# First attention of a sandwich kernel: two heads in each group of 32 rows, eight PSUM banks taken by turns, and new orders of work

**Profile.** One profiled execution on the slowest core, in us unless ns is written; L12 is line 12 of the kernel. 1 busy time (PEld: TensorE's weight loads), 2 busy tenths in 40 slices (PEclk: granted clock), 3 DMA queues, 4 the chain that ended last, 5 costly groups with the idle time before them and its releaser, 6 DMA issues.

```text
span 3589.5 us, 112465 instructions
## 1 busy us (share of the span) xinstructions
PE 3380.1 (94%) x43110; PEld 2173.7 (61%) x43110; DVE 2978.7 (83%) x3208; ACT 2104.3 (59%) x3357; POOL 2441.1 (68%) x2590
## 2 busy tenths in 40 slices
PE   7999968999999999999999999999999999999985
PEld 4566635666666666666666666666666666666653
DVE  5566667888899888888898988888888888889874
ACT  3455545666665666666665665666566666666652
POOL 0000047788888778887888878888777888778861
PEclk8999989999999999999999999999999999999997
DMA  2000001111111111211111111111111112111111
GB/s 69 0 0 0 1 1 35 35 33 29 52 35 41 35 33 34 53 45 29 33 32 48 47 41 35 27 32 50 45 38 33 33 35 53 38 35 31 33 35 35
DMA packets 92809, 121.06 MB, mean 34 GB/s; under 512 B 24896, under 2 KB 43072, under 8 KB 92480
## 3 DMA queue, kind: packets, MB, share of 16 engines
q1 hardware_dynamic: 81680, 102.71, 11.4%
q10 hardware_dynamic: 10800, 13.87, 1.4%
HBM read 20.01 MB, written 2.10 MB: 6 GB/s over the span
## 4 chain that ended last, share of the span: by engine, by line
PE 53%; DVE 16%; issue 9%; ACT 4%; SPq 2%; POOL 2%; DMA 1%; DVEq 0%; ACTq 0%; POOLq 0%
PE quad L623 15%; PE bank L716 8%; PE wide L658 6%; PE bank L673 6%; PE quad L636 5%; PE wide L696 4%; PE bank L771 3%; DVE area_d L1665 3%; DVE area_d L1649 3%; DVE sumsq L1640 3%; PE quad L757 3%; PE wide L698 2%; DVE row_max L1672 2%; ACT L1198 1%; PE wide L651 1%
## 5 line engine op out<-in xcount | busy, mean ns | idle before, releaser
L1341 POOL TENSOR_TENSOR area_d<-area_d 128x1024 f32<-128x1024 f32 x384 | 907.8, 2364 | 112.3 <-DVE area_d L1649 99.6
L1350 POOL TENSOR_TENSOR area_d<-area_d,rnorm 128x1024 f32<-128x1024 f32 x384 | 745.5, 1942 | 31.1
L623 PE MATMUL quad<-w_qkv_sb,shifted 128*128 128x512 f32 x1536 | 738.7, 604 | 17.2 <-ACT v_odd L1052 8.0
L673 PEld LDWEIGHTS bank<-ident_f,area_d 128*128 128x128 f32 x3072 | 360.5, 141 | 285.0 <-issue 205.8
L1016 ACT ACTIVATE squares<-quad 128x1024 f32<-128x1024 f32 x384 | 393.0, 1024 | 234.6 <-PE quad L623 234.5
L1649 DVE TENSOR_TENSOR area_d<-quad,table 128x1024 f32<-128x1024 f32 x384 | 467.4, 1217 | 54.5 <-ACT squares L1016 46.1
L1665 DVE TENSOR_TENSOR area_d<-quad,table 128x1024 f32<-128x1024 f32 x384 | 467.2, 1217 | 46.8 <-ACT squares L1016 44.4
L673 PE MATMUL bank<-ident_f,area_d 128*128 128x128 f32 x3072 | 477.7, 278 | 13.8 <-POOL area_d L1350 6.3
L1640 DVE TENSOR_REDUCE sumsq<-squares 128x16 f32<-128x1024 f32 x384 | 460.1, 1209 | 0.0
L1045 ACT ACTIVATE area_c<-bank 128x512 f32<-128x512 f32 x384 | 226.6, 590 | 332.6 <-PE bank L673 332.5
L623 PEld LDWEIGHTS quad<-w_qkv_sb,shifted 128*128 128x128 f32 x1536 | 272.5, 193 | 242.9 <-issue 215.0
(11 more groups left out here) (138 smaller groups left out, 5669.0 us busy)
## 6 DMA issues: line engine op xcount, KB each, us to landing
band<-area_c SPq DMA_DIRECT2D x1440, 64.0 KB
w_qkv_sb<-in_w_qkv ACTq DMA_DIRECT2D x15, 512.0 KB, 3.8
w_o_sb<-in_w_o ACTq DMA_DIRECT2D x5, 512.0 KB, 4.9
resid<-in_x SPq DMA_DIRECT2D x4, 512.0 KB, 5.8
result<-resid SPq DMA_DIRECT2D x4, 512.0 KB, 3.2
w_sb<-in_w ACTq DMA_DIRECT2D x5, 341.0 KB
w_qkv_sb<-in_w_qkv SPq DMA_DIRECT2D x3, 512.0 KB, 6.8
w_sb<-in_w ACTq DMA_DIRECT2D x5, 192.0 KB, 2.5
```

What stands on the lines that cost most here:

```text
L623: last = mm(unit_ps[u % 2][:, i * CHUNK:(i + 1) * CHUNK], shifted[odd][:, tile * P:(tile + 1) * P], w_qkv_sb[:, at:at + CHUNK], start=True ...
L673: last = mm(turn_ps[:, i * P:(i + 1) * P], rotated[:, u, at:at + P], ident_f[:, :], start=True, stop=True, is_transpose=True)
L1341: tt(rotated[:, u, :], rotated[:, u, :], by_sin[:, u % 2, :], ALU.add).then_inc(rotation_done, 1)
L1350: tt(unit, unit, rnorm[:, tile, side, :].unsqueeze(2).broadcast_to([P, HEADS, HEAD_DIM]), ALU.mult)\
```

**Old kernel.**

- median of 3 runs: 3599.26 us
- profiled execution: 3591.34 us, span 3589.5 us
- mean granted TensorE clock: 0.978
- PE busy: 3380.1 us (94%)
- DVE busy: 2978.7 us (83%)
- POOL busy: 2441.1 us (68%)
- ACT busy: 2104.3 us (59%)

**Task.**

```python
# x: (16, 256, 128) f32; LN = layernorm without scale and shift, eps 1e-5
def first_attention(x, W_down, tokeys, toqueries, tovalues, W_unify, b_unify):  # 16 heads of 8
    xd = (x @ W_down).reshape(b, t, 16, 8)
    keys    = einsum('bthk,hik->bthi', xd, tokeys) * 8 ** -0.25
    queries = einsum('bthk,hik->bthi', xd, toqueries) * 8 ** -0.25
    values  = einsum('bthk,hik->bthi', xd, tovalues)
    attn = softmax(einsum('bqhs,bkhs->bhqk', queries, keys), -1)
    out = einsum('bhqk,bkhs->bqhs', attn, values).reshape(b, t, 128)
    return out @ W_unify + b_unify

x = x + LN(first_attention(LN(x), ...))
y = LN(x)
for i in range(6):                      # not touched by the change
    y = local_attention_layer(shift_tokens(y), ...) + y     # 16 heads of 64, windows of 32
    y = gated_ffn_layer(shift_tokens(y), ...) + y
return x + LN(y)
```

**Modification.** Two heads now share 32 partitions, 16 each, so that queries stand in two sets and keys in four blocks of their own; a block's keys are copied with a scale of zero on the other head's rows. There are two projections of queries and keys for a sequence, two turns of the maxima and two additions of them. Keys' products are made for four heads at once, into all four banks of `rest`, and the exponentials follow in two halves. Queries, keys and the turned input have two buffers each, by even and odd sequences. All eight banks are handed out by turns to the small products, and each engine's order in a step is new. Of the layernorm ahead of it, three of four parts are squared on VectorE and no longer on ScalarE.

```diff
-        qk_w = area_e[:, 8 * P:16 * P].rearrange("p (s g n) -> p s g n", s=2, g=A_GROUPS)
+        qk_w = area_e[:, 8 * P:12 * P].rearrange("p (s g n) -> p s g n", s=2, g=A_SETS)
...
-        a_s_ps = bank[0:4]
-        a_st_ps = wide_half
-        a_o_ps = bank[4]
-        a_m_ps = bank[5]
+        lane = bank[0:4] + [rest[:, i * CHUNK:(i + 1) * CHUNK] for i in range(4)]
+        a_xt_at, a_v_at = lane[0][:, 0:TOKENS], lane[6][:, 0:TOKENS]
+        a_q_at = [lane[0][:, 0:TOKENS], lane[0][:, 0:TOKENS]]
+        a_k_at = [lane[0][:, TOKENS:2 * TOKENS], lane[0][:, TOKENS:2 * TOKENS]]
+        a_max_at = [lane[6][:, 0:TOKENS], lane[6][:, 0:TOKENS]]
+        a_mix_at = [lane[4][:, 0:TOKENS], lane[3][:, 0:TOKENS], lane[5][:, 0:TOKENS], lane[5][:, 0:TOKENS]]
+        a_ot_at = [lane[4], lane[2]]
+        a_on_at, a_y_at, seq_at = lane[7][:, 0:TOKENS], lane[1][:, 0:TOKENS], lane[5][:, 0:TOKENS]
...
+                mm(a_q_at[g], qk_w[:, 0, g, :], a_xt[odd], start=True, stop=True)
+                mm(a_k_at[g], qk_w[:, 1, g, :], a_xt[odd], start=True, stop=True).then_inc(a_qk_ps, 1)
...
-            def a_keys(n, place, g, pair):
-                pe.wait_ge(a_lowered, nth(n, A_GROUPS, g))
...
-                for kb in range(TILES):
-                    for i in range(2):
-                        j = 2 * pair + i
-                        rows = slice(j * A_ROWS, (j + 1) * A_ROWS)
-                        last = mm(a_st_ps[i][:, kb * TOKENS:(kb + 1) * TOKENS], a_qk[rows, 1, g, kb * P:(kb + 1) * P],
-                                  a_qk[rows, 0, g, :], start=True, stop=True)
+            def a_keys(n, place, odd, u):
+                if u == 0:
+                    pe.wait_ge(a_lowered, nth(n, A_SETS, 0))
...
                 for kb in range(TILES):
                     for j in range(A_PER_GROUP):
+                        rows = slice(j * A_ROWS, (j + 1) * A_ROWS)
+                        last = mm(rest[:, j * CHUNK + kb * TOKENS:j * CHUNK + (kb + 1) * TOKENS],
+                                  a_k[odd][rows, u, kb * P:(kb + 1) * P], a_q[odd][rows, u // 2, :], start=True, stop=True)
...
+            def a_step(seq, odd, place=None):      # TensorE's order; on[...] conditions cut
+                    a_turn_x(*at[0])
+                    a_mix(*at[2], 3)
+                    a_project_v(*at[1])
+                    a_scores(*at[1], 3)
+                    a_keys(*at[1], 1)
+                    a_project(*at[0], 0)
+                    a_turn_out(*at[2], 1)
+                    a_mix(*at[1], 0)
+                    a_turn_max(*at[1], 1)
+                    a_scores(*at[0], 0)
+                    a_keys(*at[1], 2)
+                    a_project(*at[0], 1)
+                    a_mix(*at[1], 1)
+                    a_keys(*at[1], 3)
+                    a_scores(*at[0], 1)
+                    turn_normed_seq(*at[3])
+                    a_turn_out(*at[1], 0)
+                    a_turn_normed(*at[2])
+                    a_mix(*at[1], 2)
+                    a_turn_max(*at[0], 0)
+                    a_scores(*at[0], 2)
+                    a_keys(*at[0], 0)
+                    a_unify(*at[2])
...
+            def a_take_k(n, place, odd, u):
...
+                av(a_k[odd][:, u, :], a_k_at[u // 2], ACT.Identity, bias=key_rows[:, u % 2, 1:2],
+                   scale=key_rows[:, u % 2, 0:1]).then_inc(a_k_sb, 1)
...
+            def a_step(seq, odd, place=None):      # VectorE's order; on[...] conditions cut
+                    a_scale_x(*at[0])
+                    a_maxima(*at[1], 2, 1)
+                    a_add_bias(*at[3])
+                    centre_seq(*at[3], 0)
+                    a_take_v(*at[1])
+                    a_maxima(*at[1], 3, 0)
+                    a_maxima(*at[1], 3, 1)
+                    variance_seq(*at[3], 0)
+                    a_divide(*at[2], 1)
+                    add_normed_seq(*at[3])
+                    a_lower(*at[1], 1)
+                    centre_seq(*at[3], 1)
+                    a_maxima(*at[0], 0, 0)
+                    a_maxima(*at[0], 0, 1)
+                    variance_seq(*at[3], 1)
+                    scale_seq(*at[3])
+                    a_maxima(*at[0], 1, 0)
+                    a_maxima(*at[0], 1, 1)
+                    a_divide(*at[1], 0)
+                    a_lower(*at[0], 0)
+                    a_maxima(*at[0], 2, 0)
...
             def ln_input(c):
...
+                tt(ln_sq[:, rows, :], ln_xc[:, rows, :], ln_xc[:, rows, :], ALU.mult).then_inc(ln_squared, 1)
```

More of the change, by code:

```diff
@@ L168, in build @@
         side = A_GROUPS * TOKENS
[L169 to L172, removed]
+        a_q = [flat[:, i * 2 * TOKENS:(i + 1) * 2 * TOKENS].rearrange("p (g n) -> p g n", g=A_SETS) for i in range(2)]
+        a_k = [flat[:, (i + 1) * side:(i + 2) * side].rearrange("p (g n) -> p g n", g=A_GROUPS) for i in range(2)]
+        a_v = flat[:, 3 * side:4 * side].rearrange("p (t h r) -> p t h r", t=TILES, h=A_HEADS)
+        a_os = area_d[:, 8 * CHUNK:10 * CHUNK].rearrange("p (g n) -> p g n", g=A_GROUPS)
+        a_nmax = sb("a_nmax", [P, A_SETS, TILES, P])
         a_inv = sb("a_inv", [P, 2, TILES, A_HEADS // 2])
@@ L177, in build @@
         quad = ctx.enter_context(nc.psum_tensor("quad", [P, 4 * CHUNK], f32))
+        rest = ctx.enter_context(nc.psum_tensor("rest", [P, 4 * CHUNK], f32))
         bank = [quad[:, i * CHUNK:(i + 1) * CHUNK] for i in range(4)]
-        bank += [ctx.enter_context(nc.psum_tensor(f"bank{i}", [P, CHUNK], f32)) for i in range(4, 6)]
-        wide = ctx.enter_context(nc.psum_tensor("wide", [P, 2 * CHUNK], f32))
+        bank += [rest[:, i * CHUNK:(i + 1) * CHUNK] for i in range(2, 4)]
+        wide = rest[:, 0:2 * CHUNK]
         proj = bank[0:2]
@@ L381, in a_fold_weights, with a_turn_x, a_project @@
             def a_fold_weights():
[L383 to L390, removed]
+                mm(rest[:, 0:CHUNK], w_down_sb[:, :], qk_pad_sb[:, :, :, :].rearrange("p s g n -> p (s g n)"), start=True,
+                   stop=True).then_inc(a_w_ps, 1)
+                mm(rest[:, CHUNK:CHUNK + P], w_down_sb[:, :], v_block_sb[:, :], start=True, stop=True).then_inc(a_w_ps, 1)
+                pe.wait_ge(a_w_sb, 2)
+            def a_turn_x(n, place, odd):
                 pe.wait_ge(a_x_ready, nth(n, 1, 0))
                 if place != 0:
-                    pe.wait_ge(a_k_sb, nth(n - 1, A_GROUPS, A_GROUPS - 1))
+                    pe.wait_ge(a_maxed, nth(n - 1, A_BLOCKS, 4))
                 for t in range(TILES):
-                    last = mm(a_m_ps[:, t * P:(t + 1) * P], a_x[:, t, :], ident_f[:, :], start=True, stop=True,
+                    last = mm(a_xt_at[:, t * P:(t + 1) * P], a_x[:, t, :], ident_f[:, :], start=True, stop=True,
                               is_transpose=True)
                 last.then_inc(a_xt_ps, 1)
-            def a_project(n, place, g):
+            def a_project(n, place, odd, g):
                 if g == 0:
@@ L424, in a_scores @@
                         rows = slice(j * A_ROWS, (j + 1) * A_ROWS)
[L425 to L440, removed]
+                        last = mm(quad[:, j * CHUNK + t * TOKENS:j * CHUNK + (t + 1) * TOKENS],
+                                  a_q[odd][rows, u // 2, t * P:(t + 1) * P], a_k[odd][rows, u, :], start=True, stop=True)
@@ L441, in a_turn_max @@
+                last.then_inc(a_scored, 1)
+            def a_turn_max(n, place, odd, g):
+                if g == 0:
+                    pe.wait_ge(a_maxed, nth(n, A_BLOCKS, 3))
+                    if place != 0:
+                        pe.wait_ge(a_exped, nth(n - 1, A_BLOCKS, 7))
+                elif g == 1:
+                    pe.wait_ge(a_maxed, nth(n, A_BLOCKS, 7))
+                    pe.wait_ge(a_exped, nth(n, A_BLOCKS, 3))
                 for t in range(TILES):
-                    last = mm(a_m_ps[:, t * P:(t + 1) * P], a_nmax[:, t, :], ident_f[:, :], start=True, stop=True,
-                              is_transpose=True)
+                    last = mm(a_max_at[g][:, t * P:(t + 1) * P], a_nmax[:, g, t, :], ident_f[:, :], start=True,
+                              stop=True, is_transpose=True)
@@ L477, in a_mix @@
-                if g > 0:
-                    pe.wait_ge(a_o_sb, nth(n, A_GROUPS, g - 1))
+                        pe.wait_ge(a_o_sb, nth(n - 1, A_GROUPS, 3))
+                elif u == 2:
+                    pe.wait_ge(a_lowered, nth(n, A_SETS, 1))
+                    pe.wait_ge(a_o_sb, nth(n, A_GROUPS, 0))
+                    pe.wait_ge(a_exped, nth(n, A_BLOCKS, 3))
+                elif u == 3:
+                    pe.wait_ge(a_lowered, nth(n, A_SETS, 1))
+                    pe.wait_ge(a_exped, nth(n, A_BLOCKS, 5))
@@ new lines, in a_keys, with a_mix @@
+                last.then_inc(a_keyed, 1)
+            def a_mix(n, place, odd, u):
+                if u == 0:
+                    pe.wait_ge(a_exped, nth(n, A_BLOCKS, 2))
+                    pe.wait_ge(a_v_sb, nth(n, 1, 0))
+                elif u == 1:
```

(170 more changed lines are left out.)

389 lines of the change are left out of this document (142 added, 247 removed).

**Predicted.** The prediction took the first attention to become bound by the exchange of banks between engines, no longer by TensorE: 5.7 us saved on 14 to 15 sequences, about 82 us, less 7, giving 3524 us, from 3488 to 3590.

**Effect.** The kernel now needs 1.7% less time.

The kernel after takes 3530.69 us (median of 4 runs, 3526.88 to 3531.57), the kernel before on the same chip 3595.44 us: a ratio of 0.9826, 95% interval 0.9807 to 0.9844, or 64.7 us less.

A forecast was written before the change was run, and what follows sets the result against it.

The forecast's parts named there:

- TensorE sets the pace before the change: First attention, steady stretch 180 to 225 us: TensorE busy 41.7 of 45 us, about 24.7 of 26.7 us a sequence.
- four heads abreast halve the keys' products: First attention: four keys' products of four heads replace eight of two, about 4.4 us less a sequence.
- a period of 21 us follows: First attention: a sequence takes 21 us in place of 26.7, saving 5.7 us.
- the exchange of banks: First attention: engines wait on each other in turn for the eight banks; 14.4 us plus some 5 bound the period.
- the saving holds for 14 to 15 sequences: First attention: 5.7 us saved on each of 14 to 15 sequences, about 82 us.
- the start and dips of the clock cost 7 us: 7 us taken off the saving for VectorE's squares in the start and for dips of the clock.
- the layers neither win nor lose: The six layers after the first attention keep their orders, so nothing is won or lost there.
- The rival: First attention: TensorE's clock falls to 0.74 or below, a sequence takes 28 us, ending about 3620 us; slower got 0.11.
- The chances: Whole kernel: faster 0.84, same 0.05, slower 0.11.

**Why the prediction was right, and where it was wrong.**

The change made the kernel 64.7 us faster (3595.44 to 3530.69 us, ratio 0.9826, 0.9807 to 0.9844). The main cause is work taken off TensorE in the first attention: its busy time fell from 25.0 to 18.4 us a sequence and the period from 26.9 to 20.35, by the same 6.6 us, so that the stage ended at 400.0 us in place of 488.1. With the keys' products, the projections and the turns of the maxima made twice, in the new orders and banks, the stage ended at 459.2 us: two thirds of the gain (59.2 of 88.1 us) came back, though this put back only 5.0 of the 6.6 us. Then 28.3 us were lost again in the six layers, by the place of their code alone.

- That TensorE sets the pace before the change: right. It was busy 41.74 of 45 us at the full granted clock, and the period then fell by as much as its busy time. (The period before was read as 26.7 us from a count of exponentials; from one result to the next it was 26.9.)
- That four heads abreast halve the keys' products: right. A product of four heads takes 1.04 us, one of two took 1.13; about 4.4 us a sequence were forecast for this, 2.2 for the projections, 0.8 for the turns. TensorE's busy time fell by 6.6 us in all, not 7.4: it keeps 18.4 us, where 17.3 were forecast.
- That a period of 21 us follows: nearly right, it is 20.35. But the terms named for it, 14.4 us for scores and maxima and some 5 for what borrows their banks, give 19.4, so 1.6 us of the 21 had no source. That it is then bound by the exchange of banks "and no longer by TensorE": too strong. TensorE is still busy 91% of the time (40.73 of 45 us), and with each keys' product made twice, about 3.3 us a sequence, the stage ended 33.7 us later. The exchange does have a share: at doubled work TensorE's waits fell from 1.9 to 0.9 us.
- That the saving holds for 14 to 15 sequences, 82 us at 5.7: the sum is about right, its parts are not. Twelve periods saved 6.6 us each, 79 us, and the last three results, when the overlapping steps run empty, took 6.5 us more than before, with an unexplained wait of 2.76 us at the loop's exit and the granted clock at 0.50 behind it.
- That the start and dips of the clock cost 7 us, VectorE's squares among them: wrong in sign. The first sequence leaves the stage at 108.9 us in place of 124.1, and the granted clock from 45 to 90 us is 0.89 where it was 0.74. With TensorE's work doubled as above the first sequence left at 123.3 us, so nearly all of these 15.2 us hang on TensorE's work too. What the clock has of it, and what the squares cost by themselves, was not tested.
- That the layers neither win nor lose, since they keep their orders: this step failed. From the first to the last addition to the stream they take 2969.5 us, 2941.2 before. The code ahead of them had changed length on each engine. With the layers' code moved back to its old place modulo 256 instructions on TensorE, VectorE and ScalarE, and the same work, they took 2940.8 us and the kernel 3504.18 us. In the kernel before, with its code moved the other way, they took 2966.7 us. Moving TensorE's code back alone gave 2951.8 us, so TensorE bears 17.7 us of the loss; the other 10.6 went with VectorE's and ScalarE's code, and VectorE's five unexplained waits in that run sum to 10.4 us.
- The rival, that a TensorE with more pauses falls to a lower clock: it did not come about in the steady stretch; the granted clock is 1.00 from 90 to 360 us at 91% busy. It fell behind the loop's exit, for some 10 us. (Its 17.3 us at a clock of 0.74 are 23.4 us and not "over 24".)
- The chances, 0.84 for faster and 0.05 for the same, were too sure. The gain is clear of noise, but it is 1.7% (1.6 to 1.9); where faster is to mean by 2% or more, what came is the case that got 0.05, and the forecast of 3524 us itself lay hardly beyond that margin.

That the total of 3524 us came out within 7 us is luck in part, since two terms missed in opposite ways: the stage saved 88 us where 75 were reckoned, start included, and the layers lost 28 where nothing was.

What the waits are: VectorE stood 2.1 to 2.3 us with nothing that the profile shows to wait for, once in each turn of the layers' loop, in straight code after the exit of an inner loop. Counted in the trace (a weight load and its matmul are two instructions), three of TensorE's waits in the first layer, of 0.7 to 1.6 us, lie 768 and 5120 instructions apart to within one, which is 3 and 20 times 256. A fourth, of 1.8 us, does not lie on this grid; it stayed when TensorE's code alone was moved back and went when VectorE's and ScalarE's were moved too, so it looks like VectorE's wait handed on. The Trainium skill, page "Runtime: NRT & Kernel Launch", section "Instruction fetch mechanics", says that an engine's code is fetched in blocks of 16 KiB, 256 instructions, by a DMA queue of its own, and that a branch breaks the fetch ahead. The trace agrees on the blocks: its largest instruction queue moved 3.69 MB in 225 packets, 16.4 KB each (a second one 0.93 MB in 113 packets, 8.2 KB each). The same section calls the cost of crossing a block "mostly hidden"; here TensorE's waits at such places took 0.7 to 1.6 us each, and the measurement decides. That the place of the code makes the loss is shown by the three kernels with moved code. That it is the fetch that the engines waited for is read from these distances and not shown; no run showed why some crossings are hidden and others not.

What is left of the stage's gain, 28.9 us, is not settled in full. A period with doubled work is 24.3 us and before it was 26.9; of the 2.6 us between, TensorE's waits are 1.0 (1.9 to 0.9) and its busy time 1.6 (25.0 to 23.4), in part since a product repeated right behind itself takes 0.8 us and not 1.0. So in that run about 1 us a sequence can be put down to orders and banks; in the kernel after itself TensorE waits as long as before, 1.9 us. How the old orders would do with the smaller work was not tested.

**What to carry to other kernels.**

Compare the length of the stages that a change does not touch, not only of those that it does: here 28 of 88 us were lost in code that nobody edited, and only the time between two fixed instructions of each trace shows it. Where new waits have "issue" for a releaser and stand at the same place of each turn of a loop, move the code, by one more unrolled step or by counts on an unused semaphore in idle time ahead of it, before looking for a cause in data or banks. And before a pipeline is said to have passed from one engine to an exchange between engines, read how much of the period that engine is still busy.

**What was not expected of the hardware.**

- The place of code is worth 26 us of 3530 in this kernel (3530.39 with the code as the change left it and the eight matmuls of a keys' product in another order, 3504.18 with it moved, the same work and the same chip).
- The order of matmuls on different rows hardly mattered. With neighbours in the order of heads 0, 1, 0, 1, 2, 3, 2, 3, the eight matmuls of a product took 1.16 us, where in the order 0, 1, 2, 3, 0, 1, 2, 3 they took 1.04 to 1.15. If a matmul that waits for its rows held up all behind it, the first order would need three turns in place of two, by an estimate from the 1.04 us about 1.5 us. That matmuls on free rows go ahead of those that wait is read from this time alone.
- The same product repeated at once costs less than the first: two products for four heads took 1.83 us from start to the next start, one about 1.0.
- A short wait can cost more than itself. TensorE waited 2.76 us behind the exit of the first attention's loop in the kernel after, and 1.99 us in the old kernel with its code moved; both times the granted clock was then 0.50 for 10 us or more, and the next result came 5 to 7 us late. In the old kernel with its code in place there was no such wait, and the clock stayed at 1.00 there.
